# Token-stationary matmuls for the 128-slot expert tiles, and GpSimd's small transfers moved beside the 256-slot tiles

## The chip, the cores and the metric

The kernel runs on the 8 cores of one Trainium2 chip. Cores 0 to 3 are one die, 4 to 7 the other. Each core computes its own 2,048 tokens (half of the tokens of one of four sequences) and writes them; no core waits for another. The metric is the device time in microseconds (us) of the slowest core.

## The reference, cut to what matters

```python
x = layernorm(x + attention(x, W_Q, W_K, W_V, W_O))     # causal, 16 heads, d = 1024
normed = rmsnorm(x)
topk_w, topk_idx = top_k(softmax(normed @ router_weight.T), 2)   # 8 experts
for e in range(8):
    gu = normed @ gate_up_weight[e].T                   # 1024 -> 2 x 2816
    gate, up = gu[..., :2816], gu[..., 2816:]
    out_e = (silu(gate) * up) @ down_weight[e].T        # 2816 -> 1024
    moe_out += combine[..., e] * out_e
x = layernorm(x + alpha * moe_out)
```

Every token goes to two of eight experts, and only the chosen experts are computed for it.

## The kernel before, in words

The first half (attention, output projection, both norms, router) is untouched by the change. The second half is the expert stage, which this case is about. Every expert's tokens are gathered into slots. The slots form 23 tiles: 16 tiles of 256 slots (here called M tiles) and 7 of 128 slots (S tiles), in the order M S M, M S M, ... seven times, then two M (`tile_order`, `TILES`; tile 0 is M, tile 1 is S, tile 2 is M, tile 3 is M, tile 4 is S). `ROWS0` counts blocks of 128 slots ahead of a tile.

The hidden size of 2816 is cut into `HC` = 22 chunks of 128. For every chunk TensorE does `gate_up` (lines 562 to 578): eight matmuls for the gate (L573) and eight for the up part (L576), with a 128x128 block of weights stationary and the tile's transposed tokens `xt` moving, 256 or 128 columns. The result is hidden-major in one PSUM bank `pb[g % 3]`. ScalarE takes the silu (`sil`, L672), VectorE multiplies with the up part into `hid` (L1022), and two chunks later (`LAG`) TensorE's `down` (L588) multiplies `hid` (stationary) with the down weights, 512 columns a matmul: four for an M tile, two for an S tile. At a tile's end VectorE scales the down result out of PSUM into `ev` (L1033). Beside that, `turn` (L556) transposes the next tile's gathered token rows `xrow`, eight transposes for 128 rows, after chunks 6 and 14 (`TURN_AT`), and VectorE copies them to `xt` (L1010). TensorE runs its instructions in program order, so a wait in `turn` holds everything behind it.

An expert's weights lie in 11 SBUF pieces `gd[0]` to `gd[10]`, each with the gate, up and down weights of two chunks. GpSimd issues one indirect DMA for each piece and tile (`load_gd`, L1130). `load_gd(t, k)` is issued while tile t-1 runs, once the down matmuls of its chunks 2k and 2k+1 are done (semaphore `p_d`). Where tile t has the expert of tile t-1 the row indices are out of bounds and next to nothing is moved; where the expert changes, all of the piece is. A piece is read in fp32 from `wgd`, or for k = 2, 5, 8 in bf16 from `wgdb`.

GpSimd issues the small transfers too, on the same queue: `load_rows` (gather of 128 token rows into `xrow`, L1140), `load_factors` (128 combine factors into `wsl`, L1149) and `add_rows` (adds 128 rows of `ev` to the residual in HBM, L1158). Their places between the weight pieces are set by the loop at the end of `gpsimd_program`. In step t of it the rows of tile t+1 are gathered behind piece 1, the adds of tile t-2 go behind piece 0, and the factors of tile t go behind piece 10. Issues are in program order there too.

Of the kernel before, what the change touches and what calls it, by code (L numbers as in the profile page):

```python
# [141 lines left out]
NTL = len(TILES)  # L142
ROWS0 = [sum(n // 128 for _, n in TILES[:i]) for i in range(NTL + 1)]
NEV = 3
# [7 lines left out]
TURN_AT = [6, 14]  # L152
# [19 lines left out]
NCST = 318  # L172


def build_nc():
# [17 lines left out]
    xres = nc.dram_tensor("xres", [TOK + 128, D], F32, kind="Internal").ap()  # L193
# [94 lines left out]

    oG = oY
# [90 lines left out]
    v_hid = sem("v_hid")  # L380
    v_ev = sem("v_ev")
# [25 lines left out]
    def unit_bank(slot, u):  # L407

        return pb[4 + 2 * ((slot + 1) % 2) + u % 2]

    def tensor_program(e):
# [152 lines left out]
        def gate_up(t, hc):  # L564
            n, g = TILES[t][1], HC * t + hc
# [26 lines left out]
        for t, (base, n) in enumerate(TILES):
            e.wait_ge(v_xt, ROWS0[t + 1])
            for k in range(HC + LAG):
                if k < HC:
                    gate_up(t, k)
                    if t + 1 < NTL and k in TURN_AT[0:TILES[t + 1][1] // 128]:
                        turn(ROWS0[t + 1] + TURN_AT.index(k))
                if k >= LAG:
                    down(t, k - LAG)  # L600

    def scalar_program(e):
# [63 lines left out]
        for t, (base, nn) in enumerate(TILES):  # L666
            for hc in range(HC):
                g = HC * t + hc
# [3 lines left out]
                e.activation(sil[g % NSIL][:, 0:nn], pb[g % 3][:, 0:nn], AF.Silu).then_inc(a_sil, 1)  # L672
# [15 lines left out]
    def vector_program(e):  # L688
# [327 lines left out]
        for t, (base, n) in enumerate(TILES):  # L1016
            for hc in range(HC):
                g = HC * t + hc
                e.wait_ge(a_sil, g + 1)
                if g >= NHID:  # L1020
                    e.wait_ge(p_d, g - NHID + 1)
                e.tensor_mul(hid[g % NHID][:, 0:n], sil[g % NSIL][:, 0:n], pb[g % 3][:, 256:256 + n]).then_inc(v_hid, 1)  # L1022
                if t + 1 < NTL and hc in TURN_AT[0:TILES[t + 1][1] // 128]:
                    turned_out(t + 1, TURN_AT.index(hc))
            e.wait_ge(p_d, HC * (t + 1))
# [27 lines left out]
    def gpsimd_program(e):  # L1053
# [112 lines left out]
        e.wait_ge(v_idx, 1)  # L1166
        for t in range(NTL):
# [10 lines left out]
            load_factors(t)  # L1178
# [3 lines left out]
        for t in (NTL - 2, NTL - 1):  # L1182
            for tq in range(TILES[t][1] // 128):
                add_rows(t, tq)

    def sync_program(e):
# [22 lines left out]
        for tt in range(NT):  # L1209
# [8 lines left out]
            if tt == 0:  # L1218
                e.dma_start(out=xres[TOK:TOK + 128, :], in_=xo[0:128, :]).then_inc(l_trash, 16)
# [109 lines left out]
```

## Time and profile before

| | us |
|---|---|
| median of 3 runs | 2342.16 (2338.38 to 2342.73) |
| the profiled execution | 2345.4 |
| its span, slowest core (core 2) | 2343.7 |
| fastest core of it (core 5) | 2294.3 |
| spans of cores 0 to 3 | 2320.3, 2336.7, 2343.7, 2329.6 |
| spans of cores 4 to 7 | 2309.6, 2294.3, 2309.9, 2295.5 |

The span runs from a core's first to its last instruction. The profiled execution took 1.7 us more than its span and 3.2 us more than the median of the runs. On core 2 the expert stage runs from 1090 to 2276 us of the span. In the rows below PE is TensorE, PEld its weight loads, DVE VectorE, ACT ScalarE, POOL GpSimd; an idle time stands in brackets with what ended it, and "issue" means that nothing in the profile ended it.

### The profile page before, as it was taken

What the parts mean: (1) busy time and instruction counts of PE and PEld (TensorE: products, weight loads), DVE (VectorE), ACT (ScalarE), POOL (GpSimd) and SP (SyncE); (2) the same over time, 40 slices, a digit from 0 to 9 for tenths busy, and PEclk for the clock granted to TensorE, in tenths of its full rate; (3) what the DMA queues carried; (4) which work ended last, traced back from release to release, by engine and by line L of the source; (5) the groups of instructions that cost most, each with busy time, mean ns of one, the idle gap of its engine ahead of it and who ended that gap; (6) DMA issues with size and microseconds to landing.
All of it is one profiled execution on the core that took longest, in us unless ns stands there. A gap on an engine that the chain in (4) does not pass through costs nothing.

```text
span 2343.7 us, 43500 instructions; the slowest of 8 cores (2294.3 to 2343.7 us)
## 1 busy us (share of the span) xinstructions
PE 2082.8 (89%) x15027; PEld 1284.9 (55%) x15292; DVE 785.9 (34%) x1687; ACT 863.8 (37%) x1326; POOL 539.0 (23%) x559
## 2 busy tenths in 40 slices
PE   6899999999999979873999999999999999999980
PEld 3333434343433324452777777777777777777760
DVE  3434343434343355444222221222222222222215
ACT  0476777767776876510111111111111111111114
POOL 2111111202121100002333322433234233342300
PEclk9999999999999989966999999999999999999995
DMA  9364644444444352262159489396693985949819
GB/s 150 63 91 75 93 81 79 81 86 82 90 81 77 64 181 91 100 213 80 18 88 211 88 143 195 67 198 129 118 192 66 193 159 93 197 81 180 155 24 298
DMA packets 67439, 278.38 MB, mean 119 GB/s; under 512 B 32848, under 2 KB 33360, under 8 KB 52752
## 3 DMA queue, kind: packets, MB, share of 16 engines
q0 software_dynamic: 53088, 219.19, 51.6%
q1 hardware_dynamic: 14144, 56.39, 7.1%
q8 instruction: 135, 2.21, 0.4%
q14 instruction: 72, 0.59, 0.1%
HBM read 867.52 MB, written 92.29 MB: 410 GB/s over the span
## 4 chain that ended last, share of the span: by engine, by line
PE 81%; DVE 6%; issue 6%; ACT 3%; DMA 3%; another core or an unknown queue 0%; DVEq 0%; ACTq 0%; POOL 0%; POOLq 0%; SPq 0%
PE sc L576 16%; PE sc L573 16%; PE pa L588 12%; PE pa L505 9%; PE pa L427 8%; PE sc L485 6%; PE pa L437 5%; PE sc L588 3%; PE pa L472 2%; ACT pt L645 2%; PE pa L462 1%; DMA out<-outsb 1%; PE pa L445 1%; PE pa L456 1%; PE pa L556 1%
## 5 line engine op out<-in xcount | busy, mean ns | idle before, releaser
L645 ACT ACTIVATE pt<-sc,bnd 128x1024 bf16<-128x1024 f32 (+1 forms) x576 | 586.0, 1065 | 203.6 <-PE sc L485 196.7
L672 ACT ACTIVATE sil<-sc 128x256 f32<-128x256 f32 (+1 forms) x506 | 176.9, 352 | 1002.0 <-PE sc L576 955.8
L1022 DVE TENSOR_TENSOR hid<-sil,sc 128x256 bf16<-128x256 f32 (+1 forms) x506 | 190.9, 380 | 887.2 <-ACT sil L672 737.0
L573 PE MATMUL sc<-xt,gd 128*128 128x256 bf16 (+1 forms) x4048 | 463.0, 257 | 11.1 <-DMA gd<-wgd,wdix 6.6
L576 PE MATMUL sc<-xt,gd 128*128 128x256 bf16 (+1 forms) x4048 | 462.3, 257 | 8.2 <-issue 8.2
L573 PEld LDWEIGHTS sc<-xt,gd 128*128 128x128 bf16 x4048 | 357.4, 98 | 150.6 <-issue 20.8
L576 PEld LDWEIGHTS sc<-xt,gd 128*128 128x128 bf16 x4048 | 352.1, 98 | 39.7 <-issue 7.3
L588 PE MATMUL pa<-gd,hid 128*128 128x512 bf16 x1180 | 342.9, 380 | 22.6 <-issue 9.0
L505 PE MATMUL pa<-pt,vv 128*128 128x512 bf16 (+3 forms) x1224 | 330.1, 357 | 24.8 <-DVE pt L812 17.5
L1130 POOL DMA_INDIRECT gd<-wgd,wdix x184 | 183.6, 998 | 529.1 <-PE pa L588 497.9
L485 PE MATMUL sc<-qT,kT 64*128 64x512 bf16 (+3 forms) x1280 | 223.0, 361 | 28.2 <-ACT pt L645 23.0
L427 PE MATMUL pa<-xsb,wqkb 128*128 128x512 bf16 x742 | 188.8, 396 | 28.7 <-DMA xsb<-xw 18.3
L485 PEld LDWEIGHTS sc<-qT,kT 64*128 64x128 bf16 x1280 | 60.4, 93 | 262.2 <-issue 260.8
L588 PEld LDWEIGHTS pa<-gd,hid 128*128 128x128 bf16 x1210 | 118.5, 98 | 95.9 <-issue 5.2
L505 PEld LDWEIGHTS pa<-pt,vv 128*128 128x128 bf16 x1280 | 91.0, 99 | 139.0 <-issue 112.1
L588 PE MATMUL sc<-gd,hid 128*128 128x512 bf16 x360 | 136.9, 380 | 2.9 <-DVE hid L1022 1.8
L427 PEld LDWEIGHTS pa<-xsb,wqkb 128*128 128x128 bf16 x768 | 70.3, 100 | 121.9 <-issue 57.1
L1091 POOL TENSOR_TENSOR sq<-kT 128x512 bf16<-128x512 bf16 x64 | 68.5, 1070 | 263.8 <-DVE kT L714 132.4
L437 PE MATMUL pa<-wvb,xsb 128*128 128x256 bf16 x1024 | 121.2, 273 | 3.2 <-issue 1.3
L1130 POOL DMA_INDIRECT gd<-wgdb,wsix x69 | 68.7, 996 | 196.8 <-PE pa L588 179.5
L437 PEld LDWEIGHTS pa<-wvb,xsb 128*128 128x128 bf16 x1024 | 96.5, 98 | 26.8 <-issue 14.5
L1140 POOL DMA_INDIRECT xrow<-xn,tix x39 | 38.2, 979 | 286.3 <-DVE tix L955 274.7
(194 smaller groups left out, 1273.5 us busy)
## 6 DMA issues: line engine op xcount, KB each, us to landing
wgdb<-wgd POOLq DMA_DIRECT2D x64, 768.0 KB, 8.0
gd<-wgdb SPq DMA_DIRECT2D x11, 1536.0 KB, 16.2
xsb<-xw POOLq DMA_DIRECT2D x8, 1024.0 KB, 38.1
xot<-xo SPq DMA_DIRECT2D x16, 512.0 KB, 3.5
xres<-xh SPq DMA_DIRECT2D x16, 512.0 KB, 2.8
zb<-xres SPq DMA_DIRECT2D x16, 512.0 KB, 11.6
out<-outsb SPq DMA_DIRECT2D x16, 512.0 KB, 8.7
wqkb<-wqk POOLq DMA_DIRECT2D x8, 512.0 KB, 8.5
```

The lines of the kernel that those rows point to most:

```text
L427: m = e.matmul(o[:, :], wqkb[j % 2][:, c0 + dc * 128:c0 + (dc + 1) * 128], xsb[:, hw * 4096 + dc * 512:hw * 4096 + (dc + 1) * 512], start= ...
L437: m = e.matmul(o[:, t * 256:(t + 1) * 256], xsb[:, x0 + dc * 512:x0 + dc * 512 + 128], wvb[g % 2][:, dc * 256:(dc + 1) * 256], start=(dc = ...
L485: m = e.matmul(sc[n % 2][:, hh * 512 + c0:hh * 512 + c0 + w], kT[j % 2][hh * 64:(hh + 1) * 64, c * 128:(c + 1) * 128], qT[j % 2][hh * 64:( ...
L505: m = e.matmul(pa[slot % 2][:, hh * 512 + q0:hh * 512 + 512], vones(j // 2 % 2, c, 2 * (j % 2) + hh), pt[n % 3][:, hh * 512 + c0:hh * 512 ...
L573: e.matmul(o[:, 0:n], gu[hc // 2][:, w0 + dc * 128:w0 + (dc + 1) * 128], x[:, dc * n:(dc + 1) * n], start=(dc == 0), stop=(dc == 7))
L576: m = e.matmul(o[:, 256:256 + n], gu[hc // 2][:, w0 + D + dc * 128:w0 + D + (dc + 1) * 128], x[:, dc * n:(dc + 1) * n], start=(dc == 0), s ...
L588: m = e.matmul(pb[3 + 2 * tq + half][:, :], hid[g % NHID][:, tq * 128:(tq + 1) * 128], wd[hc // 2][:, w0:w0 + 512], start=(hc == 0), stop= ...
L645: e.activation(pt[n % 3].rearrange("p (h q) -> p h q", h=2)[:, :, 0:w], sc[n % 2].rearrange("p (h q) -> p h q", h=2)[:, :, 0:w], AF.Exp, s ...
L672: e.activation(sil[g % NSIL][:, 0:nn], pb[g % 3][:, 0:nn], AF.Silu).then_inc(a_sil, 1)
L1022: e.tensor_mul(hid[g % NHID][:, 0:n], sil[g % NSIL][:, 0:n], pb[g % 3][:, 256:256 + n]).then_inc(v_hid, 1)
L1091: e.tensor_tensor(sq[r % 2][:, :], t, t, ALU.mult).then_inc(g_sq, 1)
L1130: e.indirect_dma_start(out=gd[k][:, :], out_offset=None, in_=table, in_offset=bass.IndirectOffsetOnAxis(ap=rows, axis=0), bounds_check=las ...
```

## The change

M tiles keep their code. S tiles are computed the other way round, in 11 pairs of chunks. In `gate_up_pair` the 128 tokens of `xt` are stationary and the weights of two chunks move: eight matmuls of 512 columns (gate and up of both chunks, 4 x 128), whose result is token-major in one bank. ScalarE takes the silu of both gate parts in one instruction, VectorE writes the product to `hrow` (bf16, token-major), TensorE turns it back to hidden-major with two 128x128 transposes into the same bank (`turn_pair`), and VectorE copies that into `hid` (`product_out`). `down_pair` then does four matmuls of 512 columns. The first `gate_up` of the M tile that follows is moved ahead of the S tile's last pair, so that it stands where `turn_pair` would wait.

In the GpSimd loop, the step whose pieces are issued while an S tile runs (`beside_short`) holds only the 11 weight pieces. What stood there moves to the step behind it (`behind_short`), which is issued while the following M tile runs: the gather of the rows of tile t directly behind piece 0, the adds of tile t-3 behind piece 1, the factors of tile t-1 behind piece 3, the adds of tile t-2 behind piece 4. Unused slots are now added to 256 spare rows of `xres` in place of 128, even and odd blocks apart.

```diff
-TURN_AT = [6, 14]
+TURN_AT = {256: [6, 14], 128: [3, 7]}
...
+        def gate_up_pair(t, k):
+            g = G0[t] + k
+            e.wait_ge(l_gd[k], 16 * (t + 1))
+            e.wait_ge(v_hid, g - 2)
+            w4 = gu[k].rearrange("p (a n) -> p a n", a=4)
+            o4 = pb[g % 3].rearrange("p (a n) -> p a n", a=4)
+            for dc in range(8):
+                m = e.matmul(o4, xt[t % 2][:, dc * 128:(dc + 1) * 128], w4[:, :, dc * 128:(dc + 1) * 128],
+                             start=(dc == 0), stop=(dc == 7))
+            m.then_inc(p_u, 1)
+
+        def turn_pair(t, k):
+            g = G0[t] + k
+            h = HROW[(t, k)]
+            e.wait_ge(v_hrow, h + 1)
+            back = pb[g % 3].bitcast(BF16)
+            for c in range(2):
+                m = e.transpose(back[:, c * 128:(c + 1) * 128], hrow[h % 2][:, c * 128:(c + 1) * 128], idb[:, :])
+            m.then_inc(p_hrow, 1)
+
+        def down_pair(t, k):
+            g = G0[t] + k
+            if k == 0:
+                e.wait_ge(v_ev, 2 * ROWS0[t])
+            e.wait_ge(v_hid, g + 1)
+            for c in range(2):
+                for half in range(2):
+                    m = e.matmul(pb[3 + half][:, :], hid[g % NHID][:, c * 128:(c + 1) * 128],
+                                 wd[k][:, c * D + half * 512:c * D + half * 512 + 512],
+                                 start=(k == 0 and c == 0), stop=(k == PAIRS - 1 and c == 1))
+            m.then_inc(p_d, 1)
...
+                for k in range(PAIRS + 1):
+                    if k < PAIRS:
+                        gate_up_pair(t, k)
+                        turn_next(t, k)
+                    else:
+                        e.wait_ge(v_xt, ROWS0[t + 2])
+                        gate_up(t + 1, 0)
+                    if k >= 1:
+                        turn_pair(t, k - 1)
+                    if k >= 2:
+                        down_pair(t, k - 2)
+                down_pair(t, PAIRS - 1)
...
         for t in range(NTL):
+            beside_short, behind_short = short(t - 1), short(t - 2)
             for k in range(HC // 2):
                 load_gd(t, k)
-                if k == 1 and t + 1 < NTL:
+                if behind_short:
+                    if k == 0:
+                        load_rows(t)
+                    if k == 1:
+                        add_tile(t - 3)
+                    if k == 3:
+                        load_factors(t - 1)
+                    if k == 4:
+                        add_tile(t - 2)
+                elif k == 0 and t >= 2 and not beside_short:
+                    add_tile(t - 2)
+                if k == 1 and t + 1 < NTL and not beside_short:
                     load_rows(t + 1)
-                if k == 0 and t >= 2:
-                    for tq in range(TILES[t - 2][1] // 128):
-                        add_rows(t - 2, tq)
             if t == 0:
                 e.wait_ge(l_wtab, 16)
                 e.wait_ge(v_oix, 1)
-            load_factors(t)
+            if not beside_short:
+                load_factors(t)
```

GpSimd's order, first place: steps 2 and 3 of the loop, issued while tile 1 (S) and then tile 2 (M) run. `gd_124` is piece 0, `gd_125` piece 1, `gd_134` piece 10; `xres<-ev` is an add, `xrow` a gather of rows, `wsl` factors. Before, step 2:

```order
L1130 DMA gd_124<-wgd,wdix 128x6144
L1158 DMA xres<-ev_145,six 2176x1024
L1158 DMA xres<-ev_146,six 2176x1024
L1130 DMA gd_125<-wgd,wdix 128x6144
L1140 DMA xrow_149<-xn,tix 128x1024
L1140 DMA xrow_150<-xn,tix 128x1024
L1130 DMA gd_126<-wgdb,wsix 128x6144
```

and step 3 (the first of the change of expert):

```order
L1130 DMA gd_124<-wgd,wdix 128x6144
L1158 DMA xres<-ev_147,six 2176x1024
L1130 DMA gd_125<-wgd,wdix 128x6144
L1140 DMA xrow_151<-xn,tix 128x1024
L1130 DMA gd_126<-wgdb,wsix 128x6144
```

Step 3 in the changed kernel (step 2 holds the 11 pieces and nothing else):

```order
L1225 DMA gd_124<-wgd,wdix 128x6144
L1235 DMA xrow_149<-xn,tix 128x1024
L1235 DMA xrow_150<-xn,tix 128x1024
L1225 DMA gd_125<-wgd,wdix 128x6144
L1253 DMA xres<-ev_145,six 2304x1024
L1253 DMA xres<-ev_146,six 2304x1024
L1235 DMA xrow_151<-xn,tix 128x1024
L1225 DMA gd_126<-wgdb,wsix 128x6144
L1225 DMA gd_127<-wgd,wdix 128x6144
L1244 DMA wsl<-wtab,wix 128x1 x2
L1225 DMA gd_128<-wgd,wdix 128x6144
L1253 DMA xres<-ev_147,six 2304x1024
```

The gathers into `xrow_149` and `xrow_150` (the rows of tile 3, which `turn` takes in tile 2 after chunks 6 and 14) stood one step earlier, behind piece 1 of step 2; now they stand directly behind piece 0 of step 3. Two adds and two factor loads have moved into step 3 as well.

TensorE's order, second place: inside tile 1 (S), chunks 4 and 5. Before (`sc`, `pa` are PSUM banks):

```order
L573 MATMUL sc1<-xt1_136,gd2_126 128x128 x8
L576 MATMUL sc1<-xt1_136,gd2_126 128x128 x8
L588 MATMUL sc1<-gd1_125,hid4_141 128x512
L588 MATMUL pa0<-gd1_125,hid4_141 128x512
L573 MATMUL sc0<-xt1_136,gd2_126 128x128 x8
L576 MATMUL sc0<-xt1_136,gd2_126 128x128 x8
L588 MATMUL sc1<-gd1_125,hid0_137 128x512
L588 MATMUL pa0<-gd1_125,hid0_137 128x512
```

and the same two chunks of gate and up in the changed kernel (pair 2), with the transposes of pair 1 and the down matmuls of pair 0:

```order
L618 MATMUL sc0<-gd2_126,xt1_136 128x512 x8
L628 MATMUL sc1<-idb_67,hrow1_162 128x128 x2
L638 MATMUL sc1<-gd0_124,hid2_139 128x512
L638 MATMUL pa0<-gd0_124,hid2_139 128x512
L638 MATMUL sc1<-gd0_124,hid2_139 128x512
L638 MATMUL pa0<-gd0_124,hid2_139 128x512
```

Thirty-two matmuls of 128 columns have become eight of 512, two transposes are added, and the four down matmuls stay.

## Rows read from the trace of the kernel before

**Rows 1.** The page: span, and the chain that ended last, by engine.

```profile
span 2343.7 us, 43500 instructions; the slowest of 8 cores (2294.3 to 2343.7 us)
PE 81%; DVE 6%; issue 6%; ACT 3%; DMA 3%; another core or an unknown queue 0%; DVEq 0%; ACTq 0%; POOL 0%; POOLq 0%; SPq 0%
```

**Rows 2.** Stretches, core 2: S tiles first gate load to next tile's; first, last, sum.

```profile
core 2: us, PE busy (x) PEld busy (x) DVE busy (x) ACT busy (x) POOL busy (x), PEclk, DMA share, GB/s
1158.65:1192.79 34.14, 30.27 (x406) 24.89 (x412) 10.08 (x28) 6.03 (x22) 16.57 (x17) 1.00 0.28 48
...
2068.59:2102.27 33.68, 30.48 (x406) 24.95 (x412) 10.11 (x28) 6.04 (x22) 16.63 (x17) 1.00 0.26 49
sum 238.97, PE 214.84 PEld 175.52 DVE 70.69 ACT 42.30 POOL 117.05; mean PE 30.69 PEld 25.07 DVE 10.10 ACT 6.04 POOL 16.72
```

**Rows 3.** The same seven S tiles on core 5, their sum.

```profile
sum 219.07, PE 213.23 PEld 173.58 DVE 70.01 ACT 42.74 POOL 116.87; mean PE 30.46 PEld 24.80 DVE 10.00 ACT 6.11 POOL 16.70
```

**Rows 4.** Timeline of PE, core 2: chunks of tile 2 (M), of tile 4 (S).

```profile
1203.37 0.38 PE L588 MATMUL sc<-gd,hid 128*128 128x512 bf16 x1
...
1204.23 1.04 PE L573 MATMUL sc<-xt,gd 128*128 128x256 bf16 x8
...
1206.84 1.04 PE L573 MATMUL sc<-xt,gd 128*128 128x256 bf16 x8
...
1337.48 0.61 PE L573 MATMUL sc<-xt,gd 128*128 128x128 bf16 x8
...
1338.81 0.61 PE L573 MATMUL sc<-xt,gd 128*128 128x128 bf16 x8
```

**Rows 5.** Timeline of PE, core 2, tile 4 (S), chunk 11: start, us, idle before.

```profile
1328.56 0.38 PE L588 MATMUL pa<-gd,hid 128*128 128x512 bf16 x1 [1.97 <-issue]
```

**Rows 6.** Groups by line and form: ScalarE and VectorE on a 256-wide chunk.

```profile
L672 ACT ACTIVATE sil<-sc 128x256 f32<-128x256 f32 x352 | 134.5, 384 | 799.9 <-PE sc L576 776.1 <-remote 17.1 <-issue 6.7
L1022 DVE TENSOR_TENSOR hid<-sil,sc 128x256 bf16<-128x256 f32 x352 | 147.5, 420 | 727.6 <-ACT sil L672 664.9 <-PE pa L588 34.3 <-issue 28.4
```

**Rows 7.** Timeline of POOL, core 2, tile 2 (M): first issues of a new expert.

```profile
1202.68 1.01 POOL L1130 DMA_INDIRECT gd<-wgd,wdix  x1 [5.04 <-PE pa L588]
1203.99 1.61 POOL L1158 DMA_INDIRECT xres<-ev,six  x1 [0.30 <-issue]
1207.90 1.04 POOL L1130 DMA_INDIRECT gd<-wgd,wdix  x1 [2.29 <-PE pa L588]
1209.24 0.98 POOL L1140 DMA_INDIRECT xrow<-xn,tix  x1 [0.31 <-issue]
```

**Rows 8.** Timeline of PE, same stretch: the turn behind chunk 6.

```profile
1208.59 0.61 PE L556 MATMUL pa<-idb,xrow 128*128 128x128 bf16 x8
```

**Rows 9.** DMA packets of core 2 in 1204.5 to 1216.5, then 1216.5 to 1219.5.

```profile
DMA packets 128, 1.58 MB, mean 131 GB/s; under 512 B 0, under 2 KB 0, under 8 KB 0
...
DMA packets 148, 0.56 MB, mean 186 GB/s; under 512 B 22, under 2 KB 22, under 8 KB 143
```

**Rows 10.** Core 5: the issue of piece 0 and DMA packets in 1184 to 1194.

```profile
1182.98 1.01 POOL L1130 DMA_INDIRECT gd<-wgd,wdix  x1 [5.14 <-PE pa L588]
...
DMA packets 159, 1.66 MB, mean 166 GB/s; under 512 B 12, under 2 KB 12, under 8 KB 30
```

**Rows 11.** Stretches, core 2: DMA share while a new expert's weights come in.

```profile
1215.00:1230.00 15.00, 14.89 (x118) 11.44 (x119) 2.52 (x6) 1.92 (x5) 2.87 (x3) 1.00 0.97 167
...
1290.00:1305.00 15.00, 14.03 (x109) 10.54 (x109) 2.10 (x5) 1.92 (x5) 2.95 (x3) 1.00 1.01 170
```

**Rows 12.** Waits of PE in 1085 to 2280, core 2: total, times, longest.

```profile
PE sc L573 <- DMA gd<-wgd,wdix: 6.6, 4, 2.1
```

**Rows 13.** Stretches: the six M tiles ahead of an S tile (3 to 18), sums, core 2 and core 5.

```profile
sum 355.39, PE 345.65 PEld 260.58 DVE 74.93 ACT 50.59 POOL 108.90; mean PE 57.61 PEld 43.43 DVE 12.49 ACT 8.43 POOL 18.15
...
sum 347.18, PE 347.18 PEld 261.00 DVE 75.05 ACT 50.70 POOL 108.95; mean PE 57.86 PEld 43.50 DVE 12.51 ACT 8.45 POOL 18.16
```

**Rows 14.** Stretches, core 2: PE idle ahead of the stage, its start; behind Rows 5's stall.

```profile
1084.00:1090.30 6.30, 1.01 (x8) 0.78 (x8) 3.92 (x16) 0.00 (x0) 2.46 (x3) 0.50 0.04 3
1090.30:1093.50 3.20, 3.17 (x16) 2.28 (x17) 0.58 (x3) 0.00 (x0) 2.49 (x3) 0.50 0.36 82
...
1329.00:1332.40 3.40, 3.40 (x30) 2.85 (x28) 0.78 (x3) 0.56 (x3) 0.98 (x1) 0.50 0.02 0
```

More of the change, by code:

```diff
@@ L142, with short @@
 NTL = len(TILES)
+def short(t):
+    return 0 <= t < NTL and TILES[t][1] == 128
 ROWS0 = [sum(n // 128 for _, n in TILES[:i]) for i in range(NTL + 1)]
+PAIRS = HC // 2
+STEPS_IN = [HC if n == 256 else PAIRS for _, n in TILES]
+G0 = [sum(STEPS_IN[:i]) for i in range(NTL + 1)]
 NEV = 3
@@ L409, in unit_bank @@
         return pb[4 + 2 * ((slot + 1) % 2) + u % 2]
+    HROW = {}
+    for t_, (_, n_) in enumerate(TILES):
+        if n_ == 128:
+            for k_ in range(PAIRS):
+                HROW[(t_, k_)] = len(HROW)
     def tensor_program(e):
@@ new lines, in turn_next @@
+        def turn_next(t, k):
+            at = TURN_AT[TILES[t][1]]
+            if t + 1 < NTL and k in at[0:TILES[t + 1][1] // 128]:
+                turn(ROWS0[t + 1] + at.index(k))
+        for t, (base, n) in enumerate(TILES):
+            if n == 256:
+                e.wait_ge(v_xt, ROWS0[t + 1])
+                for k in range(HC + LAG):
+                    if k < HC and not (k == 0 and t > 0 and TILES[t - 1][1] == 128):
+                        gate_up(t, k)
+                        turn_next(t, k)
+                    if k >= LAG:
+                        down(t, k - LAG)
+            else:
+                e.wait_ge(v_xt, ROWS0[t + 1])
+                for k in range(PAIRS + 1):
+                    if k < PAIRS:
+                        gate_up_pair(t, k)
+                        turn_next(t, k)
+                    else:
+                        e.wait_ge(v_xt, ROWS0[t + 2])
[5 more added lines that the diff above has]
+                down_pair(t, PAIRS - 1)
@@ L666, in scalar_program @@
         for t, (base, nn) in enumerate(TILES):
-            for hc in range(HC):
-                g = HC * t + hc
+            for k in range(STEPS_IN[t]):
+                g = G0[t] + k
                 e.wait_ge(p_u, g + 1)
@@ L1016, in vector_program @@
         for t, (base, n) in enumerate(TILES):
-            for hc in range(HC):
-                g = HC * t + hc
+            at = TURN_AT[n]
+            for k in range(STEPS_IN[t]):
+                g = G0[t] + k
                 e.wait_ge(a_sil, g + 1)
[L1020 to L1025, printed above, removed]
+                if n == 256:
+                    if g >= NHID:
+                        e.wait_ge(p_d, g - NHID + 1)
+                    e.tensor_mul(hid[g % NHID][:, :], sil[g % NSIL][:, :], pb[g % 3][:, 256:512]).then_inc(v_hid, 1)
+                else:
+                    product(t, k)
+                    if k >= 1:
+                        product_out(t, k - 1)
+                if t + 1 < NTL and k in at[0:TILES[t + 1][1] // 128]:
+                    turned_out(t + 1, at.index(k))
+            if n == 128:
+                product_out(t, PAIRS - 1)
+            e.wait_ge(p_d, G0[t + 1])
             for tq in range(n // 128):
@@ L1181, in gpsimd_program @@
                 e.wait_ge(l_trash, 16)
[L1182 to L1184 removed]
+        add_tile(NTL - 2)
+        add_tile(NTL - 1)
     def sync_program(e):
```

49 lines of the change are left out of this document (31 added, 18 removed).

## The prediction

> **What bounds the kernel now.** I read the page first, then the stretches of the expert stage tile by tile, the timelines of TensorE and GpSimd, and the DMA packets. The slowest core is core 2 with a span of 2343.7 us, and 81% of its chain is TensorE [rows 1]; so TensorE's time in the expert stage counts one for one, and so does every wait there. The seven S tiles took 238.97 us on core 2, 34.1 each, and 219.07 on core 5, 31.3 each [rows 2, 3]. Their steady pace is the same on both: chunks start 1.33 us apart [rows 4]. What core 2 has more is one halt per S tile such as the 1.97 us that "issue" ended [rows 5]: nothing in the profile releases it, and I take it for late instructions, since an S chunk needs 36 TensorE instructions in 1.33 us, an M chunk 40 in 2.61. The other thing to see is DMA. An expert's weights are taken in from the moment tile 2, 5, ..., 20 (M) has freed piece 0, and for some 100 us the engines are full (share 0.97 to 1.01) [rows 11]; the last piece is waited for now already, 6.6 us in four waits [rows 12]. Beside S tiles DMA is nearly idle (0.26 to 0.28) [rows 2].
>
> **TensorE in an S tile.** Four 512-column matmuls take 1204.23 - 1203.37 = 0.86 us, 0.215 each; an S chunk of 1.33 us holds two of them, which leaves 0.90 for sixteen of 128 columns, 0.056 each [rows 4]. New pair: 8 + 4 matmuls of 512 columns are 2.58, two transposes 0.11, together 2.69 us against 2 x 1.33 = 2.66. So turning the operands round gains nothing in the steady pace. A tile is 11 x 2.69 + two turns of 0.45 = 30.5 us, seven are 213.5. The gain is in what stood around the pace: the pair's silu, product and copy (0.38 and 0.42 us at 256 wide [rows 6], the copy no more than the product) run behind 1.72 us of the next pair's gate and up plus 0.86 of down, so no wait comes in; at the tile's ends the moved `gate_up` covers them. And 28 instructions in 2.69 us ask for less than an M chunk does, so the halt goes. Core 2: 213.5 - 239.0 = **-25.5 us**; core 5: -5.6.
>
> The Trainium skill, "TensorE: Matmul & The Clock Gate", section Back-to-back issue gap, gives 81 ns a matmul at 128 columns and 131 ns at 512 for a stream with weight loads. The trace disagrees (56 and 215 ns, rows above); by the page the sum would take some 80 us more off, by the trace none.
>
> **GpSimd's small transfers.** This is the term that decides. In tile 2 the first real piece was issued at 1202.68 [rows 7] and the turn behind chunk 6 started at 1208.59 [rows 8], 5.9 us later. The rows for that turn now come directly behind this piece, where before they came a tile earlier. The down matmuls that release the piece and chunk 6 keep their distance in the order, so the gather has these 5.9 us, of which its own place behind the piece's issue takes 1.3. What does the queue do with it? In 1204.5 to 1216.5 there were 128 packets and none under 8 KB, though the add had been issued at 1203.99; then 121 packets of between 2 and 8 KB came within 3 us, which is the add [rows 7, 9]. So a small transfer waits for the whole piece before it. The gather lands at 1216.5 plus 1.5 us (half an add's bytes), 15.4 us after the piece's issue. TensorE halts 15.4 - 5.9 = 9.5 us at chunk 6 with everything behind it, on every change of expert, and all seven stand beside such an M tile: 7 x 9.5 = **+66.5 us**. The bound from below is core 5, whose piece was nearly through at 1194, 11 us after its issue (1182.98) [rows 10]: 12.5 - 5.9 = 6.6 us. From above I allow 11.5, for a gather that is spread unevenly over the engines.
>
> After a halt TensorE's clock is low. When the stage began after idle time it ran 3.2 us at a granted clock of 0.50, and the 2 us halt of rows 5 was followed by 3.4 us at 0.50 [rows 14]; 0.50 is the level of 1.2 GHz, so a halt costs some 1.6 us more. 7 x 1.6 = **+11.2 us** (bounds: nothing, and twice that).
>
> **The rest of the moved transfers.** Two adds (3 us each of full engines [rows 9]) and the two gathers (1.5 each) now stand among the weights, where every microsecond of DMA is used. The last piece lands 9 us later. TensorE comes to it 9.5 + 1.6 us later, so nothing is added; instead the waits for the last pieces go. They and what they do to the clock are 355.4 - 347.2 = 8.2 us on core 2 [rows 13]: **-8.2 us** (bounds: -8.2 and +7). The factors, a few bytes behind piece 3, are needed at the tile's end, 40 us later. GpSimd's issue times (1.0 to 1.6 us each [rows 7]) are covered: the next piece's release is over 5 us away. The wider constant table and the 256 spare rows are loads and writes long ahead of their use, at nothing; covered by the attention stage, they would cost 3 us.
>
> **Sum.** 2345.4 + 66.5 + 11.2 - 25.5 - 8.2 = 2389.4 us for the profiled execution, which lies 3.2 above the median of the runs: **2386 us**, 44 slower. Core 2 or core 1 stays the slowest; a core like core 5 loses 46 + 11 - 6 = 51 too, from further down.
>
> **Rivals.**
> - *The wait is at the last piece instead* (0.10). If gathers get through but adds and gathers still eat queue time, chunk 20 of the next tile waits 9 us for piece 10, plus clock: 7 x 10.6 - 25.5 = +49, 2391 us. For it: the waits of rows 12 exist. Against: rows 9.
> - *The halt in S tiles stays* (0.08). If it isn't a matter of instructions, core 2 keeps 20 of its 25.5 us: 2406. For it: no row names the cause. The Trainium skill, "Runtime: NRT & Kernel Launch", section Instruction fetch mechanics, says that the cost of refilling instructions is mostly hidden; by that rule these halts would be something else and stay. The trace can't settle it.
> - *The weights move slowly* (0.02). Their moving operand is now four runs of 128 columns, 2 KB apart, which no matmul of before has. At 10% more for the 88 such matmuls of a tile: 7 x 1.9 = +13, 2399.
> - *Faster* (0.07 for it together with the 0.01 near no change). The place is the DMA queue behind piece 0 of a new expert. If its engines serve the gather's rows beside the piece and it lands within 5.9 us, no halt comes; and if the saturated stretch has 9 us to spare, only the S tiles' gain is left: 2345.4 - 25.5 - 3.2 = 2317. It decides as soon as the gather is through before chunk 6 ends. For it: beside S tiles the engines are idle, so clearing GpSimd there isn't where time is lost. Against: rows 9 and the share of 1.01 in rows 11.
> - *512 columns at the page's 131 ns* (0.01): 2386 - 80 = 2306. Rows 4 speak against it.
>
> **How the numbers follow.** The forecast as worked out has 0.72. Faster (by over 0.2%, about what a measurement can tell from no change) is 0.06 + 0.01 = 0.07; within it 0.01, where the faster rival gets half through; slower 0.72 + 0.10 + 0.08 + 0.02 = 0.92. The low end has halts of 6.6 us, no clock cost: 2345.4 + 46 - 33.7 - 3.2 = 2355. The high end has halts of 11.5 us and twice the clock cost: 2345.4 + 80.5 + 22.4 - 25.5 - 3.2 = 2420; with a little of the other cases 2352 to 2425. The faster rivals lie outside.
>
> **What would show it.** In the changed kernel's waits, TensorE's line of `turn` waits for "DMA xrow<-xn" seven times, 7 to 11 us each, with a granted clock of 0.50 after it. S tiles take about 30.5 us on all cores, the pair's pace is 2.69, and their weight-load count falls. Waits for gd in M tiles are gone. I am wrong if no such wait is there, if the gather's packets lie among piece 0's, or if S tiles still take 33 us.

## The result, and the profile after

| | before | after |
|---|---|---|
| median of the runs, us | 2342.45 (10 runs) | 2396.41 (10 runs) |
| profiled execution, us | 2345.4 | 2397.2 |
| its span, slowest core | 2343.7 (core 2) | 2395.6 (core 1) |
| spans of cores 0 to 3 | 2320.3, 2336.7, 2343.7, 2329.6 | 2364.5, 2395.6, 2356.2, 2391.6 |
| spans of cores 4 to 7 | 2309.6, 2294.3, 2309.9, 2295.5 | 2373.7, 2337.8, 2351.4, 2384.5 |

The ratio of after to before is 1.0215, with a 95% interval of 1.0184 to 1.0246: 50 us slower (the two medians of the table lie 54 apart). The forecast was 2386 us, 44 slower. In some executions one die runs slower as a whole, whatever the kernel; the ratios and all medians below the table leave those out, and for a kernel with few others I give the profiled execution instead of a median.

The page of after, span and chain (by engine, then by line):

```profile
span 2395.6 us, 40074 instructions; the slowest of 8 cores (2337.8 to 2395.6 us)
PE 80%; DMA 6%; DVE 6%; issue 4%; ACT 3%; DVEq 0%; POOL 0%; ACTq 0%; another core or an unknown queue 0%; POOLq 0%; SPq 0%
PE sc L592 12%; PE sc L595 12%; PE pa L607 9%; PE pa L524 9%; PE pa L446 8%; PE sc L504 6%; PE sc L618 6%; PE pa L456 5%; DMA xrow<-xn,tix 4%; PE sc L607 3%; PE pa L491 2%; ACT pt L715 2%; PE pa L638 1%; PE sc L638 1%; PE pa L481 1%
```

Against [rows 1] DMA has doubled, and the second line names it: the gather into `xrow` holds 4% of the chain. What TensorE waited for on core 1 in 1085 to 2330 (total us, times, longest):

```profile
PE pa L575 <- DMA xrow<-xn,tix: 66.6, 7, 10.8
PE sc L595 <- issue: 11.8, 8, 3.1
PE sc L592 <- DMA gd<-wgd,wdix: 1.8, 1, 1.8
```

L575 is `turn`. Seven waits, one in each M tile that follows an S tile, 9.5 us each. The same line on core 0:

```profile
PE pa L575 <- DMA xrow<-xn,tix: 40.9, 7, 7.0
```

So 5.8 us each there. By core, 0 to 7, the totals are 40.9, 66.6, 40.9, 61.3, 62.3, 39.7, 41.9 and 67.8: in each of the pairs 0/1, 2/3, 4/5 and 6/7 one core waits about 41 us and the other 61 to 68.

The first of these halts, in the timeline of PE on core 1: the up part of chunk 6, then the turn; and ahead of it POOL's issues of piece 0 and of the two gathers:

```profile
1206.93 1.04 PE L595 MATMUL sc<-xt,gd 128*128 128x256 bf16 x8
1217.56 1.01 PE L575 MATMUL pa<-idb,xrow 128*128 128x128 bf16 x8 [9.59 <-DMA xrow<-xn,tix]
```
```profile
1201.91 0.99 POOL L1225 DMA_INDIRECT gd<-wgd,wdix  x1 [5.58 <-PE pa L607]
1203.17 0.97 POOL L1235 DMA_INDIRECT xrow<-xn,tix  x1 [0.27 <-issue]
1204.41 0.96 POOL L1235 DMA_INDIRECT xrow<-xn,tix  x1 [0.27 <-issue]
```

TensorE is ready for the turn at 1217.56 - 9.59 = 1207.97, 6.1 us after the issue of piece 0, and gets its rows 15.65 us after it. In the DMA packets of core 1 in 1205 to 1213 and in 1213 to 1216.5 one sees why:

```profile
DMA packets 113, 1.39 MB, mean 174 GB/s; under 512 B 0, under 2 KB 0, under 8 KB 0
...
DMA packets 167, 0.71 MB, mean 203 GB/s; under 512 B 36, under 2 KB 36, under 8 KB 146
```

No small packet passes for 8 us, though both gathers had been issued by 1205.4; then 110 between 2 and 8 KB come in 3.5 us. The clock behind the halt (column after POOL, core 1):

```profile
1217.60:1218.80 1.20, 1.20 (x10) 0.92 (x11) 0.06 (x1) 0.00 (x0) 0.00 (x0) 0.50 0.69 113
1218.80:1220.20 1.40, 1.40 (x5) 0.56 (x4) 0.63 (x1) 0.00 (x0) 0.00 (x0) 0.50 1.23 184
1220.20:1221.20 1.00, 1.00 (x10) 0.80 (x9) 0.00 (x0) 0.00 (x0) 0.00 (x0) 0.85 0.98 147
```

At least 2.6 us at 1.2 GHz, the lower level, as in [rows 14].

The S tiles of core 1, first, last and sum; then the sum of the six M tiles ahead of an S tile ([rows 13] before), and tile 0:

```profile
1161.09:1190.07 28.98, 28.98 (x162) 14.09 (x161) 9.84 (x25) 4.23 (x11) 10.19 (x11) 1.00 0.02 1
...
2117.13:2146.18 29.05, 29.05 (x162) 14.08 (x161) 9.84 (x25) 4.23 (x11) 10.26 (x11) 1.00 0.03 1
sum 203.33, PE 203.33 PEld 98.60 DVE 69.08 ACT 29.62 POOL 72.01; mean PE 29.05 PEld 14.09 DVE 9.87 ACT 4.23 POOL 10.29
...
sum 350.07, PE 347.78 PEld 260.80 DVE 74.64 ACT 50.23 POOL 108.99; mean PE 57.96 PEld 43.47 DVE 12.44 ACT 8.37 POOL 18.16
...
1083.04:1161.09 78.05, 64.58 (x448) 45.33 (x449) 10.26 (x26) 9.53 (x23) 22.83 (x24) 0.86 0.05 11
```

All eight cores now have 203.3 to 203.5 for the seven S tiles; the halts of [rows 2] are gone. These stretches run to the next tile's first gate load, and the last pair's work now falls behind it, so an S tile's true length has to be taken together with the M tile that follows. Without halts the seven M tiles take 421.1 us in the new code (shown below, pairs alone) against 407.5 before, so 13.6 / 7 = 1.9 us belong to each S tile: 31.0 us, 216.9 in all. TensorE's timeline in an S tile of core 1 has the pair's pace, 1179.03 - 1176.33 = 2.70 us:

```profile
1176.33 1.89 PE L618 MATMUL sc<-gd,xt 128*128 128x512 bf16 x8
1178.05 0.28 PE L628 MATMUL sc<-idb,hrow 128*128 128x128 bf16 x2
...
1179.03 1.89 PE L618 MATMUL sc<-gd,xt 128*128 128x512 bf16 x8
```

The balance of core 1 (span 2336.7 before, 2395.6 after, +58.9): gather waits +66.6; the seven M tiles behind S took 502.4 us (the line below), so 502.4 - 421.1 - 66.6 = +14.7 for the low clock after the halts; tile 0 from 68.9 to 78.0, +9.1; S tiles from 236.2 to 216.9, -19.3; M tiles ahead of S from 355.2 to 350.1, -5.1. That is +66.0; an earlier start of the stage (-3.8) and a shorter tail behind the last tiles (-4.6) with +1.2 in the last two tiles make it 58.8.

```profile
sum 502.43, PE 435.85 PEld 319.88 DVE 89.50 ACT 59.24 POOL 155.80; mean PE 62.26 PEld 45.70 DVE 12.79 ACT 8.46 POOL 22.26
```

### The profile page after: what moved, and what is told of

The parts are those of the page before. It is cut to its first block, busy times and chain, and to the rows that moved or that the text cites. A ratio compares the mean times of both kernels' runs of the same rounds, so it can differ in the third digit from the quotient of the medians.

```text
span 2395.6 us, 40074 instructions; the slowest of 8 cores (2337.8 to 2395.6 us)
## 1 busy us (share of the span) xinstructions
PE 2108.5 (88%) x13598; PEld 1218.3 (51%) x13598; DVE 791.6 (33%) x1687; ACT 851.8 (36%) x1249; POOL 538.2 (22%) x559
## 4 chain that ended last, share of the span: by engine, by line
PE 80%; DMA 6%; DVE 6%; issue 4%; ACT 3%; DVEq 0%; POOL 0%; ACTq 0%; another core or an unknown queue 0%; POOLq 0%; SPq 0%
PE sc L592 12%; PE sc L595 12%; PE pa L607 9%; PE pa L524 9%; PE pa L446 8%; PE sc L504 6%; PE sc L618 6%; PE pa L456 5%; DMA xrow<-xn,tix 4%; PE sc L607 3%; PE pa L491 2%; ACT pt L715 2%; PE pa L638 1%; PE sc L638 1%; PE pa L481 1%
## 5 line engine op out<-in xcount | busy, mean ns | idle before, releaser
L743 ACT ACTIVATE sil<-sc 128x256 f32<-128x256 f32 x352 | 134.4, 385 | 878.0 <-PE sc L595 785.8
L1111 DVE TENSOR_TENSOR hid<-sil,sc 128x256 bf16<-128x256 f32 x352 | 147.3, 421 | 735.6 <-ACT sil L743 648.5
L595 PE MATMUL sc<-xt,gd 128*128 128x256 bf16 x2816 | 369.8, 274 | 11.9 <-issue 11.8
L592 PE MATMUL sc<-xt,gd 128*128 128x256 bf16 x2816 | 371.6, 276 | 3.4 <-DMA gd<-wgd,wdix 1.8
L524 PE MATMUL pa<-pt,vv 128*128 128x512 bf16 (+3 forms) x1280 | 341.0, 357 | 18.7 <-DVE pt L886 16.4
L592 PEld LDWEIGHTS sc<-xt,gd 128*128 128x128 bf16 x2816 | 278.6, 99 | 110.2 <-issue 8.0
L595 PEld LDWEIGHTS sc<-xt,gd 128*128 128x128 bf16 x2816 | 277.0, 98 | 48.2 <-issue 14.8
L607 PE MATMUL pa<-gd,hid 128*128 128x512 bf16 x1056 | 290.9, 385 | 0.5 <-issue 0.5
L607 PEld LDWEIGHTS pa<-gd,hid 128*128 128x128 bf16 x1056 | 104.4, 99 | 93.6 <-issue 5.6
L618 PE MATMUL sc<-gd,xt 128*128 128x512 bf16 x616 | 144.4, 379 | 0.0
L1225 POOL DMA_INDIRECT gd<-wgdb,wsix x69 | 68.9, 999 | 245.9 <-PE pa L607 195.7
## 6 DMA issues: line engine op xcount, KB each, us to landing
gd<-wgdb SPq DMA_DIRECT2D x11, 1536.0 KB, 15.3
```

The costliest lines, as they stand in the source:

```text
L524: m = e.matmul(pa[slot % 2][:, hh * 512 + q0:hh * 512 + 512], vones(j // 2 % 2, c, 2 * (j % 2) + hh), pt[n % 3][:, hh * 512 + c0:hh * 512 ...
L592: e.matmul(o[:, 0:n], gu[hc // 2][:, w0 + dc * 128:w0 + (dc + 1) * 128], x[:, dc * n:(dc + 1) * n], start=(dc == 0), stop=(dc == 7))
L595: m = e.matmul(o[:, 256:256 + n], gu[hc // 2][:, w0 + D + dc * 128:w0 + D + (dc + 1) * 128], x[:, dc * n:(dc + 1) * n], start=(dc == 0), s ...
L618: m = e.matmul(o4, xt[t % 2][:, dc * 128:(dc + 1) * 128], w4[:, :, dc * 128:(dc + 1) * 128], start=(dc == 0), stop=(dc == 7))
L743: e.activation(sil[g % NSIL][:, :], pb[g % 3][:, 0:256], AF.Silu).then_inc(a_sil, 1)
L1111: e.tensor_mul(hid[g % NHID][:, :], sil[g % NSIL][:, :], pb[g % 3][:, 256:512]).then_inc(v_hid, 1)
```

## Experiments

Each expectation stands as it was recorded ahead of its run. Times are medians unless said otherwise; the kernel before had 2336.1 (8 executions), 2339.0 (10) and 2340.1 us (16) on the chips of the three groups: experiments 1, 2, 3 and 6; 4, 5, 7 and 8; 9 to 11. Two theories were at stake: that the gather behind piece 0 causes the loss; and, about the "issue" halts, what makes them.

**1. The S code alone, GpSimd's order as before** (`e2_pairs_only`).

```diff
-                if behind_short:
-                    if k == 0:
-                        load_rows(t)
...
-                if k == 1 and t + 1 < NTL and not beside_short:
+                if k == 1 and t + 1 < NTL:
                     load_rows(t + 1)
+                if k == 0 and t >= 2:
+                    add_tile(t - 2)
```

The rest of the changed loop (adds and factors) goes back as well.

> Only the S tiles' new TensorE, ScalarE and VectorE code, with GpSimd's order of the kernel before. Theory: S tiles (with the tail that stands behind the moved gate_up) take 30.9 us on every core, as in the changed kernel, against 33.4 to 34.6 on cores 0 to 3 before; no xrow waits; the time is 2342 - 22 = 2320 us, ratio 0.99. Rival (the S tiles' gain comes from the small transfers that left them): S tiles near 33 us on cores 0 to 3, halts there ended by issue, time near 2340.

2318.1 us, ratio 0.9885 (0.9786 to 0.9984). On its slowest core, 7, the S tiles' sum and tile 0, and on core 1 the seven M tiles behind S:

```profile
sum 203.40, PE 203.39 PEld 98.60 DVE 69.11 ACT 29.58 POOL 108.69; mean PE 29.06 PEld 14.09 DVE 9.87 ACT 4.23 POOL 15.53
...
1084.78:1155.40 70.62, 64.70 (x447) 45.58 (x448) 10.35 (x26) 9.62 (x23) 22.81 (x24) 0.89 0.07 12
...
sum 421.08, PE 421.08 PEld 313.90 DVE 88.88 ACT 59.14 POOL 119.48; mean PE 60.15 PEld 44.84 DVE 12.70 ACT 8.45 POOL 17.07
```

So the new S code is worth some 20 us (18 by the medians, 27 by the ratio, whose interval is wide), and the moved transfers cost 70 to 80 (this and after's 50 together; the two profiled executions, 2316.7 and 2397.2, lie 80 apart). The S halts go with the code, although GpSimd issues the same transfers beside the S tile as before (POOL busy 108.69 us of 203.40, against 117.05 of 238.97 in [rows 2]).

**2. GpSimd's new order alone, S code as before** (`e3_gpsimd_only`): the kernel before with the new loop of `gpsimd_program`.

> The kernel before with GpSimd's new order alone; S tiles computed the old way. Theory (late instructions make the halts of S tiles on cores 0 to 3): halts ended by issue stay, S tiles 33 to 34 us on cores 0 to 3 and 31.3 on 4 to 7; xrow waits of 6 to 11 us in the seven M tiles as in the changed kernel; 2342 + 75 = 2417 us, ratio 1.03. Rival (the burst of small transfers beside an S tile makes its halts): S tiles 31.3 us on all cores, 2396 us.

2387.7 us, ratio 1.0181 (1.005 to 1.0313). My number was wrong and the rival's 2396 the nearer one. The halts at the gather are there (63.4 us in seven waits on core 1), but the S tiles of the die that halts in tile 0 hardly halt any more. It is die 1 on this chip: with the kernel before its cores had spans of 2313.6 to 2366.2 us, those of die 0 at most 2308.4. Here die 1 takes 1 to 2 us more than die 0 in all seven S tiles. Core 5, tile 0 and the sum of the S tiles:

```profile
1084.53:1153.44 68.91, 61.76 (x447) 44.38 (x448) 10.44 (x26) 9.73 (x23) 22.80 (x24) 0.93 0.08 13
...
sum 220.59, PE 213.24 PEld 173.58 DVE 70.77 ACT 42.77 POOL 81.42; mean PE 30.46 PEld 24.80 DVE 10.11 ACT 6.11 POOL 11.63
```

**3. The gather beside the S tile again, the rest of the change kept** (`e1_gather_back`).

```diff
                 if behind_short:
-                    if k == 0:
-                        load_rows(t)
...
-                if k == 1 and t + 1 < NTL and not beside_short:
+                if k == 1 and t + 1 < NTL:
```

> The changed kernel with one move undone: the gather of a tile's rows is issued beside the S tile again, behind piece 1; adds and factors stay beside the M tile. Theory (a small transfer waits for the whole weight piece ahead of it): TensorE's waits for xrow in tiles 2, 5, ..., 20 go (66.6 us on core 1 of the changed kernel, 40 to 48 on the early core of a pair) and the clock's 2 us behind each. But two adds of 3 us each still stand among the weights, and TensorE is no longer late: the core of a pair whose weights come slower waits some 6 us for piece 10 in the next M tile, 7 times, so 2345 to 2370 us. Rival (the gather's place is all that costs): no such waits for gd, 2320 us. Rival (something else delays the turn): xrow waits stay and the time stays near 2396.

The profiled execution took 2350.25 us, 47 less than after's. No core waits for `xrow`. What TensorE waits for instead, on core 4, the slowest (11.9 us on core 6, where it is least):

```profile
PE sc L592 <- DMA gd<-wgd,wdix: 33.4, 14, 5.2
```

**4. Of GpSimd's moves the gather alone** (`e6_gather_moved`, on the kernel of experiment 1).

```diff
+                if k == 0 and short(t - 2):
+                    load_rows(t)
-                if k == 1 and t + 1 < NTL:
+                if k == 1 and t + 1 < NTL and not short(t - 1):
                     load_rows(t + 1)
```

> The S tiles' new code with GpSimd's old order (2322 us) and one part of the change alone: the gather of the next tile's rows moves from beside the S tile to behind piece 0 of the new expert. Adds and factors stay where they were. Theory: the xrow waits of the changed kernel come back in full, 62 to 68 us on the slower core of a pair and 40 to 42 on the faster, and with them its time, 2385 to 2395 us; the adds' move cost the changed kernel nothing because TensorE was late anyway. Rival (waits come from all transfers together): xrow waits under half of that, 2350 us.

2391.2 us, ratio 1.0224 (1.0166 to 1.0281), and on core 7:

```profile
PE pa L575 <- DMA xrow<-xn,tix: 62.8, 7, 10.7
```

The longer waits are 59.1 to 62.8 us, the shorter 45.4 to 48.3, where I had 62 to 68 and 40 to 42. Experiments 3 and 4 take the change apart from both ends. The gather's place alone is enough for the whole loss (2391.2 against 2318.1 us). Putting the gather back takes 47 us off and not all: the moved adds cost some 30 us by themselves (2350.25 against 2316.7), which the halts at the gather had hidden. The two costs do not add up.

**5. The gather ahead of piece 0** (`e5_gather_first`, on after).

```diff
+                if behind_short and k == 0:
+                    load_rows(t)
                 load_gd(t, k)
                 if behind_short:
-                    if k == 0:
-                        load_rows(t)
```

> The changed kernel with two lines of GpSimd's loop exchanged: the gather of a tile's rows is issued ahead of piece 0 of the new expert in place of behind it, in the same step, beside the same M tile. Theory (the gather waits for the piece ahead of it in the queue): it lands some 3 us after its issue, long before chunk 6, and all xrow waits in M tiles go; what is left is what the moved adds cost, as with the gather beside the S tile: gd waits of 12 to 33 us a core in M tiles ahead of S tiles, 2345 to 2355 us. Rival (issuing the gather beside the M tile is too late wherever it stands): xrow waits stay, 2390 us.

2353.8 us, ratio 1.0057 (1.0031 to 1.0083): some 40 us of the loss come back by exchanging two neighbours in the queue (37 by the ratios, 42 by the profiled executions). Again the wait has moved; core 5:

```profile
PE sc L592 <- DMA gd<-wgd,wdix: 34.8, 15, 4.4
```

**6. The turn later** (`e4_turn_late`, on after): the same queue, but TensorE asks for the rows behind chunks 12 and 18, in every M tile.

```diff
-TURN_AT = {256: [6, 14], 128: [3, 7]}
+TURN_AT = {256: [12, 18], 128: [3, 7]}
```

> The changed kernel with the turns of an M tile behind chunks 12 and 18 in place of 6 and 14: 15.7 us later, while the gather was 6 to 11 us late. GpSimd's order is that of the changed kernel. Theory: xrow waits are gone; but 9 us of adds and gathers stand among the weights and TensorE is no longer late itself, so it waits for piece 10 in the next M tile: some 8 us on the slower core of each pair, 3 on the faster, 7 times. 2370 to 2390 us. Rival (the missed turn is all the cost): no gd waits, 2318 to 2325 us.

2365.9 us, ratio 1.01 (1.0057 to 1.0143), 4 below my range. No wait for `xrow` remains, and core 4 has

```profile
PE sc L592 <- DMA gd<-wgd,wdix: 40.1, 18, 4.5
```

The rival of 2318 to 2325, that the queue has room for the small transfers, is out. In 3, 5 and 6 alike the weights come late once nothing else stops TensorE: by 33 to 40 us in all on the slowest core, about 5 us at each change of expert, and by 12 to 24 us on the core with least.

**7. Piece 0 at half its bytes** (`e7_staged_zero`, on after): read in bf16, piece 2 in fp32.

```diff
-STG = [2, 5, 8]
+STG = [0, 5, 8]
```

> The changed kernel with piece 0 of every expert taken from the bf16 copy (STG = 0, 5, 8 in place of 2, 5, 8), so that the piece ahead of the gather reads half the bytes; the same number of pieces comes in bf16 as before. Theory (the halt is the piece's time in the queue): a bf16 piece takes some 7 us where an fp32 one takes 9.7 to 12, so the halts shrink by 3 to 5 us each: 3 to 4 us on the faster core of a pair, 5 to 6 on the slower, 7 times, and the time by some 30 us to 2365. Rival (a fixed latency of a gather in a busy queue): halts stay at 6 and 9.5 us and the time at 2396.

2376.0 us, ratio 1.0182 (1.0116 to 1.0247), 11 more than expected, and the waits of core 5:

```profile
PE pa L575 <- DMA xrow<-xn,tix: 37.7, 7, 6.0
PE sc L592 <- DMA gd<-wgd,wdix: 5.5, 3, 3.0
```

The halt's length follows the bytes ahead of the gather: 5.4 us each instead of 9.5 on a core of the long kind, 2.1 instead of 5.8 on core 1. What I left out is that a shorter halt uncovers the late pieces: 5.5 us here, 18.8 on core 1.

**8. The S tile's add behind piece 10** (`e8_pairs_add_last`, on the kernel of experiment 1), meant to take the last waits for pieces away.

```diff
-                if k == 0 and t >= 2:
+                if k == (HC // 2 - 1 if short(t - 2) else 0) and t >= 2:
                     add_tile(t - 2)
```

> The S tiles' new code with GpSimd's old order, but the one add that stands among a new expert's weights (the S tile's, behind piece 0) goes behind piece 10. Theory (each add takes 3 us of full engines): the weights come 3 us earlier, the last gd waits (up to 4 us a core, 352 against 347 us for the six M tiles) go, and the time is 2 to 5 us under 2322, about what can be told apart. Rival (the waits at the last pieces do not depend on it): the same 352 us.

The profiled execution took 2380.5 us, 64 more than that of experiment 1: wrong. On die 0 no wait for `gd` in M tiles is left (spans 2286.2 to 2303.9, the six M tiles at 347.2 us), but there experiment 1 had at most 0.2 us of it, so this says little on the adds' cost. Die 1 has 2350.5 to 2378.9. I had overlooked that `add_rows` waits until the adds of the tile before have landed. Core 5, POOL's timeline and then PE's:

```profile
1295.14 1.63 POOL L1253 DMA_INDIRECT xres<-ev,six  x1 [38.99 <-DMA xres<-ev,six]
1297.05 1.56 POOL L1253 DMA_INDIRECT xres<-ev,six  x1 [0.27 <-issue]
1298.88 1.05 POOL L1225 DMA_INDIRECT gd<-wgd,wdix  x1 [0.27 <-issue]
```
```profile
1313.79 0.37 PE L628 MATMUL sc<-idb,hrow 128*128 128x128 bf16 x2 [4.69 <-issue]
1317.04 0.58 PE L638 MATMUL sc<-gd,hid 128*128 128x512 bf16 x1 [2.87 <-issue]
```

GpSimd stands for 39 us, beside the M tile where that costs nothing, and then issues everything that has piled up, 0.27 us apart. During that burst TensorE halts with "issue". Core 2, on the other die, has the same wait (39.48 us at 1288.86) and the same burst, and no halt. By the sum of the seven S tiles die 1 has 235.2 to 260.1 us and die 0 at most 203.9, with the new S code on both. That is what experiments 9 to 11 look into.

**9 to 11. No burst in tile 0.** Beside tile 0 the first two steps of GpSimd's loop are issued at one go, since their pieces need no release. The edit lets each piece from the fourth on wait for a gate chunk and interleaves the two steps; once on the kernel of experiment 1 (`e10_pairs_paced`, with that kernel again beside it, `e12_pairs_again`) and once on the kernel before (`e11_before_paced`).

```diff
-        for t in range(NTL):
+        for k in range(HC // 2 + 3):
+            if k < HC // 2:
+                if k >= 3:
+                    e.wait_ge(p_u, 2 * k - 4)
+                load_gd(0, k)
...
+            if k >= 3:
+                load_gd(1, k - 3)
...
+        for t in range(2, NTL):
```

> The S code in pairs with the kernel before's GpSimd order (as in the run with pairs alone), and GpSimd's steps 0 and 1 paced by TensorE's gate chunks, so that tile 0 has no burst of gather, factor and row transfers issued back to back. Theory (while GpSimd issues indirect transfers back to back, the other engines of the cores of one die get their instructions late): the 67 to 70 us of tile 0 on one die become 59 to 60 on all eight cores, and the time is about 2322 - 9 = 2313 us. Rival (the start of the program, or something else in tile 0, holds the engines of one die): tile 0 stays at 67 to 70 us on one die, and the time is about 2322 us.

> The kernel with pairs alone once more, beside its paced form on the same chip. Both theories: about 2322 us, with tile 0 at 67 to 70 us on the four cores of one die and 59 to 60 on the others.

> The kernel before with only GpSimd's steps 0 and 1 paced in the same way; the small transfers beside the S tiles are as before. Theory (bursts): tile 0 falls to 59 to 60 us on all cores, while the S tiles of one die still take 33 to 35 us, since their burst is untouched; about 2342 - 9 = 2333 us. Rival (something else in tile 0): tile 0 stays at 67 to 70 us on one die, about 2342 us.

| | median, us | ratio to before, 95% | tile 0, eight cores | seven S tiles |
|---|---|---|---|---|
| pairs, paced | 2309.4 | 0.9868 (0.9797 to 0.9939) | 59.1 to 59.9 | 203.3 to 203.5 |
| pairs again | 2324.2 | 0.9918 (0.9881 to 0.9954) | 59.3 to 60.5, die 1: 67.8 to 77.5 | 203.3 to 203.5, cores 6, 7: 210.0, 211.7 |
| before, paced | 2331.7 | 0.9968 (0.9917 to 1.002) | 59.0 to 59.7 | 219.1 to 219.2, die 1: 234.5 to 238.4 |

All went as the theory had it (expected were 2313, 2322 and 2333 us), except that in the profile of "pairs again" die 1 halted longer in tile 0 than the 67 to 70 us expected and, on two cores, a little in S tiles. In all eleven profiles that have tile 0's burst (before, after, experiments 1 to 8, "pairs again") the four cores of one die have 66.8 to 78.0 us in tile 0 and those of the other at most 60.5; in the two paced kernels none of the sixteen cores is above 59.9. The times of "pairs, paced" and "pairs again" are 15 us apart and their intervals overlap, and the interval of "before, paced" includes 1, so the evidence is in the profiles more than in the times. "Pairs again", cores 7 and 3, the timeline of POOL at the same place:

```profile
1098.32 0.99 POOL L1225 DMA_INDIRECT gd<-wgd,wdix  x1 [0.27 <-issue]
1099.58 0.96 POOL L1244 DMA_INDIRECT wsl<-wtab,wix  x1 [0.27 <-issue]
...
1098.24 0.99 POOL L1225 DMA_INDIRECT gd<-wgd,wdix  x1 [0.27 <-issue]
1099.50 0.96 POOL L1244 DMA_INDIRECT wsl<-wtab,wix  x1 [0.27 <-issue]
```

and PE on core 7 (core 3 has no idle time there):

```profile
1094.62 0.27 PE L592 MATMUL sc<-xt,gd 128*128 128x256 bf16 x1 [1.08 <-issue]
...
1103.07 0.37 PE L595 MATMUL sc<-xt,gd 128*128 128x256 bf16 x1 [3.01 <-issue]
...
1105.63 0.39 PE L595 MATMUL sc<-xt,gd 128*128 128x256 bf16 x1 [0.48 <-issue]
1106.46 0.39 PE L595 MATMUL sc<-xt,gd 128*128 128x256 bf16 x1 [0.45 <-issue]
```

At the end one TensorE instruction comes in 0.85 us. "Before, paced" on core 4, the first S tile and the sum of seven, shows that the S tile's own burst is enough for the halts of [rows 2], with tile 0 clean:

```profile
1144.60:1179.67 35.07, 32.15 (x406) 26.17 (x412) 10.09 (x28) 6.04 (x22) 16.59 (x17) 0.95 0.28 46
...
sum 237.22, PE 214.34 PEld 175.34 DVE 70.64 ACT 42.22 POOL 117.17; mean PE 30.62 PEld 25.05 DVE 10.09 ACT 6.03 POOL 16.74
```

Are the halted instructions late because they had yet to be fetched? The profile lists the DMA packets that bring instructions as a kind of their own. In the kernel before, on core 2, the long halt of each of the seven S tiles lies over one such packet of 16 KB, 15.6 to 16.2 us into the tile (first line: the first of them, 1174.8 to 1177). Core 5 has the packet at the same place, 15.5 to 16.8 us into the tile, and no halt. In tile 0 of "pairs again", on core 7, no such packet passes from 1091 to 1119 (second line: the only queue there), and TensorE's instructions still come one by one; nor does one during the two halts of experiment 8. So a late fetch can have a part in the S tiles, but it doesn't explain tile 0 and experiment 8.

```profile
q8 instruction: 1, 0.02, 2.7%
...
q0 software_dynamic: 1360, 0.01, 2.2%
```

## Why the prediction was right, and where not

**The gather behind piece 0: right, mechanism and size.** Forecast were seven halts of 9.5 us at the turn behind chunk 6; the slowest core has 66.6 us in seven. The time from the piece's issue to the turn was put at 5.9 us and is 6.1, the rows' arrival at 15.4 (1216.5 + 1.5 - 1202.68 gives 15.3) and is 15.65. Experiment 4 shows that the gather's place alone is enough for the loss, experiment 5 that it is its place behind piece 0, and experiment 7 that the bytes ahead of it set the length. The lower bound (6.6, from core 5 before) was a little high: half of the cores have 5.7 to 6.0.

**The clock: mechanism right, mis-sized.** The term 7 x 1.6 = 11.2 us measured 14.7 on core 1, 2.1 for a halt. That remainder lies in TensorE's busy time, 435.85 us against 421.08 without halts, and not in further idle time (502.43 - 435.85 = 66.6, the waits themselves): the same matmuls took longer.

**The S tiles: size right.** Forecast 30.5 us a tile and 2.69 a pair; measured 31.0 and 2.70. The 0.5 us lie in the tile's ends. Weights as moving operand in four runs cost nothing that shows. 512 columns still take 215 ns, and experiment 1 gains 20 us, not 80 more: the trace, not the figure of the Trainium skill's page "TensorE: Matmul & The Clock Gate" (Back-to-back issue gap), held.

**The cause of the S halts: incomplete.** I put them down to 36 instructions in 1.33 us alone, and so foresaw that they stay in experiment 2. All but 1 to 2 us of them went. Each of two edits by itself takes them away: the new code (experiment 1), or the small transfers' absence beside the S tile (experiment 2). So with the short run of issues beside an S tile (eight without a gap in tile 1 of the kernel before, core 2) it takes a dense stream of instructions on TensorE too. No density is a condition in general: the step "28 instructions in 2.69 us ask for less than an M chunk does, so the halt goes" fails where the run of issues is longer. Tile 0 is an M tile and halts beside 14 issues in a row, and in experiment 8 the new S code halts more than the old one did (260.1 us on core 5 against 238.97). The Trainium skill, "Runtime: NRT & Kernel Launch", section Instruction fetch mechanics, holds the refill for mostly hidden, and by the rival that I drew from it the halts would have stayed; in tile 0 and in old S tiles the runs show halts of up to 3 us which nothing in the profile releases. That they are late instructions is not shown, and in tile 0 the packets speak against a late fetch.

**The last pieces: right only under the halt.** The waits for `gd` in M tiles fell as forecast (355.2 to 350.1 on core 1, where I had 8.2 us from core 2), because each halt gives the queue the time. Without the halt the small transfers would cost about 5 us for each change on the slowest core (experiments 3, 5, 6), not the 10.6 of the rival.

**What I did not foresee.** Tile 0, which no edit touches, went from 68.9 to 78.0 us on core 1: halts of the same kind, in a place where the profile before has them too (cores 0 to 3), and which the sum took as constant. Against the 2389.4 us that the sum gave for the profiled execution, 2397.2 is 7.8 more, and the terms account for it: tile 0 +9.1; S tiles +6.2 (-19.3 on core 1, where -25.5 was forecast for core 2); clock +3.5; last pieces +3.1; waits +0.1; against them, core 1 started from a span 7.0 shorter than core 2's, and start and tail took 7.2 off. So misses of 22.0 one way and 14.2 the other partly cancel, and that the total is off by only 8 is in part luck; the halts are what makes the number.

**What stays open.** Why one die halts and the other, with the same issues at the same times, doesn't, and which resource the burst takes, was not found. Whether the S tiles' halts and those of tile 0 have one cause is open too. Why one core of each pair has the longer waits wasn't tried.

## What to carry to other kernels

On one queue served in order, a small transfer costs the time of all that stands before it: what an engine needs next goes ahead of the big piece, not behind it, and time left over between issue and need must be counted in the queue's bytes. A stretch with idle DMA engines is the place for small transfers, so moving them out of it is paid in the full stretch, even where no wait for them appears. And an in-order issuing engine that catches up in a burst can disturb others: the new S code with paced issues was the fastest kernel here (2309.4 us, 31 less than before on the same chip, 15 of them beside the unpaced form).

## What the runs showed of the hardware

- While GpSimd issues indirect transfers in a row, 0.27 to 0.3 us after one another (14 in tile 0, 15 in experiment 8), TensorE of one die's cores halts with nothing that releases it: one instruction in 0.85 us in tile 0, single halts of 4.69 us in experiment 8. In the latter ScalarE (3.9 us) and VectorE (2.2 us) have such idle time too. The other die, under the same burst, doesn't. Spreading the issues in tile 0 removed it there on all eight cores in both kernels tried.
- A stream of 27 TensorE instructions in a microsecond (old S code) halted beside eight such issues in a row in S tiles on one die in both profiles that have both (before, and before paced). One of 10 (pairs) did not in experiment 1 or in the paced form, did by 7 to 8 us in all on two cores of "pairs again", and did by much more on die 1 of experiment 8, where the burst was longest.
- In each pair of cores one waits half as long again as the other for the same bytes (41 against 61 to 68 us). The Trainium skill, "Trainium Architecture — The Big Picture", section The hierarchy (trn2), says that such a pair shares one HBM stack. That fits the pairing; no run here shows it as the cause.
